# Two MLP products in one program, statistics and row steps in other slots: a two-layer cross-attention kernel on one core

## The chip, the cores and the metric

The kernel runs on one core of a Trainium2 chip. The metric is the device time of one execution in microseconds (us). The engines are named as in the profile: PE is TensorE (its weight loads are listed apart, as PEld), DVE is VectorE, ACT is ScalarE, POOL is GpSimd, and SP is SyncE, which issues the DMA transfers. Each engine runs its own list of instructions in order; semaphores tie the lists together.

## The reference, cut

Eight batches of 100 rows (x, 512 wide) attend to 722 rows of context, in two layers.

```python
def layer0(query, ctx):                                  # 16 heads of 32
    qn, cn = layer_norm(query, g1, b1), layer_norm(ctx, g1, b1)
    Q, K, V = qn @ wq + bq, cn @ wk + bk, cn @ wv + bv
    out = softmax(Q K^T / sqrt(32)) V                     # per batch and head
    x = query + out @ wo + bo
    y = gelu(layer_norm(x, g2, b2ln) @ w1 + b1, approximate=False)    # 512 -> 2048
    return x + y @ w2 + b2                                # 2048 -> 512

def layer1(q, ctx):                                      # 16 heads of 64, no norm ahead
    out = softmax((q Wq) (ctx Wk)^T / 8 - 2) (ctx Wv)
    out = out @ Wfc + q
    return (out - mean(out)) * rsqrt(var(out) + 1e-6) * gamma + beta
```

## The kernel before

Every fp32 operand of a product is kept as two f16 parts, a high and a low one (low = value minus high), and each product is the sum of three of the four part products (PARTS, L50). So whatever feeds a matmul is first cast (the high part, mostly ACT) and then subtracted (the low part, DVE or POOL). Statistics, rows and steps live in 7 row tiles of the 800 rows, five of 128, then 60 and 100 (ROW0, RROWS, L31).

The stages follow each other in time: preparation to about 73 us, layer-0 attention to 531, the up product of the MLP (`mlp_up`, L315) to 605, the down product (`rows_stage`, L132) to 687, layer-1 attention to the end.

**Attention.** It runs in units, one for each batch in layer 0, and each unit has 24 slots: slot j = 6g + t, group g of four heads and t a tile of the context. The tables of class `Slots` (L482) say in which slot each step stands on its engine; every engine walks the same slots, so a table sets the order. `stat` (L500) places the statistics of the next batch's context tiles on DVE (`BN_STATS` L1650 and `BN_AGGR` L1652). `take_max` (L1692) reduces the scores of a head group to their maximum on DVE, and PE's next score product for the maximum (L1119) needs the bank that it frees. `ctx_var` (L1658) then wants all six tiles' statistics. The probabilities are exp on ACT (L1450), the cast to the high part on ACT (L1460) and the low part (L803) on POOL or DVE; PE's product with V (L1174, L1175) reads both parts. `normalise` (L2093 to L2097) divides on POOL.

**Row steps.** While layer 0 still runs, each finished row tile goes through `row_sum`, `row_centre`, `row_final`, `row_hi`, `row_lo` and `row_turn`, at fixed distances ahead (L519) from its base slot (row_base, L515): out-projection plus residual, mean and variance, the second norm, the two parts, and a transpose by PE (L1219). The fifth tile (number EARLY-1 = 4) does so at the very end of layer 0. The tiles 5 and 6 follow inside `mlp_up`.

**Up product.** `mlp_up` makes 32 uses (16 blocks of 128 columns of w1, for each half of the 800 rows): twelve matmuls of 128x400 on PE (L399), GELU on ACT (L411), the high part (L439) and the low part (L441) on DVE. Between them DVE splits weights (L129), and tiles 5 and 6 are summed, normed and split: their last low part is L460, which PE's transpose (L383) waits for.

**Down product.** `rows_stage` is a program of its own, with a barrier ahead. POOL first adds the bias b2 to the seven tiles of the residual (L286). PE then makes each tile's 48 matmuls (L221), DVE adds the product to the residual (L251), ACT casts the high part (L309), DVE makes the low part (L265), PE transposes (L233) two tiles behind its products, and DVE copies the transposes out (L270). SP stores each tile of rows (L205); layer 1 begins when the last store has landed and the barrier is passed.

## Time and profile before

| | |
|---|---|
| median of 3 runs (lowest to highest) | 1460.34 us (1459.22 to 1460.71) |
| the profiled execution, its time | 1459.44 us |
| the profiled execution, its span | 1457.7 us |
| PE busy | 1373.6 us, 94% of the span |
| DVE busy | 876.9 us, 60% |
| ACT busy | 685.7 us, 47% |
| POOL busy | 451.2 us, 31% |

The span runs from the first to the last recorded instruction; the execution's own time holds 1.74 us more. The views used below: *windows* (busy time of each engine in a stretch, with the clock that TensorE was granted as a share of full speed), *waits* (which line of an engine waited for which line of another, in sum), *timeline* (single instructions with their start, their duration and in brackets the idle time of their engine ahead of them with what ended it). PE's share is nearly the whole span, so time is sought in the stretches where PE has nothing to do.

### The profile page before, as it was taken

The page shows a single profiled execution, that of the slowest core. Times are in us where ns is not written, and L with a number is a line of the kernel's source. Part 1 is how long each engine was busy: PE and PEld are TensorE (multiplying, and loading weights), DVE is VectorE, ACT ScalarE, POOL GpSimd, SP SyncE. Part 2 cuts the span into 40 slices and gives each one's busy share as a digit, 9 for nine tenths or more (in the row PEclk, how much of TensorE's full clock was granted, in tenths as well). Part 3 has the DMA queues.
Part 4 walks back from the last instruction along what each step waited for, and adds up shares of the span by engine and source line. Part 5 has one row for each costly group of instructions (what it writes and reads, how often), then busy time and mean ns, then how long its engine had stood idle before and what let it go on. Part 6 is the DMA issues. An engine that isn't in the chain of part 4 may idle for free.

```text
span 1457.7 us, 31567 instructions
## 1 busy us (share of the span) xinstructions
PE 1373.6 (94%) x12865; PEld 876.1 (60%) x12865; DVE 876.9 (60%) x1576; ACT 685.7 (47%) x1322; POOL 451.2 (31%) x493
## 2 busy tenths in 40 slices
PE   6989999999998779999999999999999999999997
PEld 4556666666664545444556666666666666666665
DVE  6768878878877758434435454455554455545565
ACT  3547666767654645221224444444444444444432
POOL 3125566666675731200001111112111111121123
PEclk9999999999999889999999999999999999999999
DMA  8226443444453044132333334123333321423321
GB/s 260 67 69 158 127 128 84 129 122 144 105 136 95 9 138 147 58 109 96 131 80 70 104 70 111 41 52 100 71 103 71 92 60 40 112 65 97 96 72 39
DMA packets 117533, 140.56 MB, mean 96 GB/s; under 512 B 49789, under 2 KB 91789, under 8 KB 115341
## 3 DMA queue, kind: packets, MB, share of 16 engines
q1 hardware_dynamic: 116201, 136.28, 34.5%
q8 instruction: 102, 1.67, 0.5%
q10 hardware_dynamic: 1188, 2.27, 0.5%
q14 instruction: 42, 0.34, 0.1%
HBM read 63.15 MB, written 21.35 MB: 58 GB/s over the span
## 4 chain that ended last, share of the span: by engine, by line
PE 47%; DVE 3%; issue 1%; ACT 1%; POOL 0%; POOLq 0%; ACTq 0%; DVEq 0%
PE attn_p_proj L1097 17%; PE attn_p_proj L1092 14%; PE attn_p_max L1119 3%; PE attn_p_sc L1314 2%; PE attn_p_sc L1150 2%; PE attn_p_sc L1149 2%; PE attn_p_pv L1178 1%; PE attn_p_proj L1241 1%; PE attn_p_pv L1177 1%; PE attn_p_pv L1179 1%; DVE attn_nmax L1692 1%; PE attn_p_max L1241 1%; DVE attn_knat L1725 1%; ACT attn_probs L1460 1%; ACT attn_knat L1489 0%
## 5 line engine op out<-in xcount | busy, mean ns | idle before, releaser
L803 POOL TENSOR_TENSOR attn_probs<-kernel_w_first,attn_probs 128x400 f16<-128x400 f32 x96 | 90.6, 944 | 673.4 <-ACT attn_probs L1460 673.4
L1692 DVE TENSOR_REDUCE attn_nmax<-attn_p_max 100x1 f32<-100x722 f32 x250 | 226.1, 904 | 120.1 <-PE attn_p_max L1119 117.6
L1097 PE MATMUL attn_p_proj<-kv_w_v,attn_ctxT 128*128 128x512 f16 (+1 forms) x1152 | 264.3, 379 | 0.0
L1450 ACT ACTIVATE kernel_w_first<-attn_p_sc,attn_score_bias 128x400 f32<-128x400 f32 x192 | 113.5, 591 | 307.9 <-PE attn_p_sc L1150 307.9
L1092 PE MATMUL attn_p_proj<-attn_ctxT,kv_w_k 128*128 128x361 f16 x1536 | 249.1, 317 | 4.1 <-DVE attn_knat L1725 3.5
L803 POOL TENSOR_TENSOR attn_probs<-attn_p,attn_probs 128x400 f16<-128x400 f32 x186 | 201.6, 1089 | 156.7 <-ACT attn_probs L1460 151.4
L1092 PEld LDWEIGHTS attn_p_proj<-attn_ctxT,kv_w_k 128*128 128x128 f16 x1536 | 144.6, 97 | 88.6 <-DVE attn_knat L1725 9.7
L1097 PEld LDWEIGHTS attn_p_proj<-kv_w_v,attn_ctxT 128*128 128x128 f16 (+1 forms) x1152 | 110.3, 101 | 111.0
L1450 ACT ACTIVATE attn_p<-attn_p_sc 128x400 f32<-128x400 f32 x192 | 96.1, 501 | 147.9 <-PE attn_p_sc L1146 143.3
L1097 PE MATMUL attn_p_proj<-l_w_v,attn_ctxT 128*128 128x512 f16 (+1 forms) x576 | 133.5, 382 | 1.0 <-DVE attn_vbuf L1731 0.9
L1092 PE MATMUL attn_p_proj<-attn_ctxT,kernel_w_first 128*128 128x361 f16 x768 | 129.2, 319 | 0.0
L1725 DVE SCALAR_TENSOR_TENSOR attn_knat<-attn_p_proj,attn_knat 128x361 f16<-128x361 f32 x128 | 68.3, 534 | 70.1 <-ACT attn_knat L1489 69.6
L1731 DVE SCALAR_TENSOR_TENSOR attn_vbuf<-attn_p_proj,attn_vbuf 128x512 f16<-128x512 f32 x96 | 66.2, 690 | 63.3 <-ACT attn_vbuf L1498 61.6
L1460 ACT CAST attn_probs<-kernel_w_first 128x400 f16<-128x400 f32 x192 | 98.8, 515 | 0.0
L1460 ACT CAST attn_probs<-attn_p 128x400 f16<-128x400 f32 x192 | 98.7, 518 | 0.0
L1092 PEld LDWEIGHTS attn_p_proj<-attn_ctxT,kernel_w_first 128*128 128x128 f16 x768 | 72.3, 98 | 38.6 <-issue 1.8
L1150 PE MATMUL attn_p_sc<-kernel_w_first,attn_kstack_b 72*128 72x100 f16 (+1 forms) x768 | 94.0, 208 | 0.0
L1149 PE MATMUL attn_p_sc<-kv_w 128*128 128x100 f16 (+1 forms) x768 | 93.5, 208 | 0.0
L803 DVE TENSOR_TENSOR attn_probs<-kernel_w_first,attn_probs 128x400 f16<-128x400 f32 (+1 forms) x96 | 55.2, 575 | 62.7 <-ACT attn_probs L1460 62.7
L1097 PEld LDWEIGHTS attn_p_proj<-l_w_v,attn_ctxT 128*128 128x128 f16 (+1 forms) x576 | 56.0, 102 | 58.1 <-issue 1.8
L1489 ACT ACTIVATE attn_knat<-attn_p_proj 128x361 f16<-128x361 f32 x128 | 60.6, 473 | 62.5 <-PE attn_p_proj L1092 62.5
L1177 PE MATMUL attn_p_pv<-attn_vbuf,attn_probs 128*128 128x65 f16 (+1 forms) x768 | 83.7, 193 | 0.0
(259 smaller groups left out, 2590.1 us busy)
## 6 DMA issues: line engine op xcount, KB each, us to landing
kv_w<-attn_knat SPq DMA_DIRECT2D x128, 180.5 KB, 3.3
attn_kstack<-attn_knat SPq DMA_DIRECT2D x192, 90.2 KB, 2.2
ctx_turned<-attn_ctxT SPq DMA_DIRECT2D x8, 1444.0 KB, 7.7
attn_ctxT<-ctx_turned SPq DMA_DIRECT2D x8, 1444.0 KB, 8.7
attn_kstack_b<-attn_knat SPq DMA_DIRECT2D x64, 180.5 KB, 3.6
attn_c<-in_ctx_dram SPq DMA_DIRECT2D x35, 256.0 KB, 3.4
kv_w_v<-in_L_xattn_w_dram SPq DMA_DIRECT2D x7, 1024.0 KB, 5.3
q_parts<-attn_probs SPq DMA_DIRECT2D x16, 200.0 KB, 2.5
```

The source lines that it names most:

```text
L803: eng.tensor_tensor(probs[:r, g % 2, 1, t, :HG * SQ], p32[:r, t % 3, :], probs[:r, g % 2, 0, t, :HG * SQ], ALU.subtract).then_inc(p_lo_mad ...
L1092: last = pe.matmul(bank[:, :HALF], w_k[:, wa, k, c0 + m * P:c0 + (m + 1) * P], ctxT[:, cpar, ca, k, n * HALF:(n + 1) * HALF], **flags)
L1097: last = pe.matmul(bank[:r, :], ctxT[:, cpar, ca, k, P * t:P * t + r], w_v[:, wa, k, c0:c0 + E], **flags)
L1149: pe.matmul(out, kstack[0][:, par, h, P * t:P * t + r], qstack[0][:, par, h, :], start=True, stop=False)
L1150: last = pe.matmul(out, kstack[1][:MR + 2 * HG, par, h, P * t:P * t + r], qstack[1][:MR + 2 * HG, par, h, :], start=False, stop=True)
L1177: pe.matmul(p_pv[:, o:o + OC], ph, v[:, :OC], start=first, stop=False)
L1450: act.activation(p32[:r, t % 3, :], p_sc[:r, t % 2, :HG * SQ], ACT.Exp, bias=bias_col[:r, 0:1] if score_bias else 0.0).then_inc(exp_made, 1)
L1460: act.copy(probs[:r, g % 2, 0, t, :HG * SQ], p32[:r, t % 3, :]).then_inc(p_hi_made, 1)
L1489: act.activation(knat[:, m, 0, cols], src, ACT.Identity, scale=1.0 / WS).then_inc(k_hi_made, 1)
L1692: dve.tensor_reduce(nmax[:SQ, hh:hh + 1], max_banks(u, g, hh)[:SQ, :, :HALF], AX.XY, ALU.max, negate=True).then_inc(max_made, 1)
L1725: dve.scalar_tensor_tensor(knat[:, m, 1, cols], p_proj[:, a % 2, :HALF], 1.0 / WS, knat[:, m, 0, cols], ALU.mult, ALU.subtract).then_inc(p ...
L1731: dve.scalar_tensor_tensor(vbuf[:r, par, t, :, DK + 1:], p_proj[:r, use(u, a) % 2, :].rearrange("p (h d) -> p h d", d=DK), rstd[:r, par, t ...
```

## The change

It has five parts.

1. `mlp_up` and `rows_stage` become one program, `mlp`: no barrier between the two products. PE goes from its 32nd use straight into the down products, with waits for the parts of hT. Weights for layer 1 are staged in two buffers that are free by then (`next_rooms`).
2. In the down product a tile's transposes stand behind the products of the next tile (before: of the next but one), its low part stands right behind its sum on DVE (`down_lo`; before, one tile later), and the last tile's product is made in two halves of 256 columns, each with its own sum, high part, low part and transposes.
3. POOL's seven additions of b2 follow the norm's last addition inside the up product (before: at the start of the down product).
4. `stat`: the statistics of context tiles 4 and 5 move from slots 13 and 14 to slots 15 and 17, in the six layer-0 units that prepare a next batch inside the loop.
5. At layer 0's end, for row tile 4 alone (`last_row`): `row_sum` one slot earlier, `row_centre` and its power (POOL) one slot earlier, `row_final` and `row_hi` two slots later, and `normalise` of head group 1 of the last batch moves on POOL from slot 20 to slot 23.

```diff
-        self.stat = {0: [0], 5: [1], 11: [2, 3], 13: [4], 14: [5]}
+        self.stat = {0: [0], 5: [1], 11: [2, 3], 15: [4], 17: [5]}
...
+        self.last_row = {2: 1, 3: 2, 4: 6, 5: 6}
...
     def row_tile(self, s, j, ahead):
-        base = (s - self.units + 1) * self.n + j - ahead
-        return self.row_base.index(base) if self.layer == 0 and base in self.row_base else None
+        slot = (s - self.units + 1) * self.n + j
+        for T, base in enumerate(self.row_base if self.layer == 0 else ()):
+            if slot == base + (self.last_row.get(ahead, ahead) if T == EARLY - 1 else ahead):
+                return T
+        return None
...
-                        if g >= 2 and has_scores:
+                        if g >= 2 and has_scores and (s, g) != (U, NG - 1):
                             normalise(s - 1, g - 2)
+                    if layer == 0 and s == U and j == NSLOT - 1:
+                        normalise(s - 1, 1)
...
+        def down_cols(T):
+            if T == RT - 1:
+                return [(slice(E // 2 * i, E // 2 * (i + 1)), row_acc[:, i, :E // 2]) for i in range(2)]
+            return [(slice(0, E), acc[:, T % 4, :])]
...
+            sp.wait_ge(acc_ready, m_tiles + 4)
+            for n in range(2):
+                next_weights.load(sp, n)
+            for T, r in enumerate(RROWS):
+                next_weights.load(sp, 2 + T)
+                sp.wait_ge(down_summed, T + len(down_cols(T)))
+                sp.dma_start(store[ROW0[T]:ROW0[T] + r, :], x1[:r, T]).then_inc(row_stored, 16)
+            sp.wait_ge(row_stored, 16 * RT)
...
+            for i, (r0, r) in enumerate(zip(ROW0, RROWS)):
+                if i == 0:
+                    pe.wait_ge(weight_split.lo_made, len(weight_split.jobs))
+                pe.wait_ge(lo_made, m_tiles if r0 + r <= QHALF else 2 * m_tiles)
+                pe.wait_ge(*((made, 2 * m_tiles - 3 + i) if i < 4 else (down_summed, i - 3)))
...
+            for T in range(RT - 1):
+                down_sum(T, 0, *down_cols(T)[0])
+                if T >= 1:
+                    down_copy(T - 1)
+                down_lo(T, 0, *down_cols(T)[0])
+                next_weights.lo(dve, T)
+            first, second = down_cols(RT - 1)
+            down_sum(RT - 1, 0, *first)
+            down_copy(RT - 2)
+            down_lo(RT - 1, 0, *first)
+            down_sum(RT - 1, 1, *second)
+            down_lo(RT - 1, 1, *second)
+            down_copy(RT - 1)
...
+            pool.wait_ge(x1_loaded, 16)
+            pool.wait_ge(b2_loaded, 16)
+            for T, r in enumerate(RROWS):
+                if T >= EARLY:
+                    pool.wait_ge(centred, nth(T))
+                pool.tensor_tensor(x1[:r, T], x1[:r, T], b2_row[:r], ALU.add).then_inc(down_biased, 1)
```

How the order moves, in three places. In each, the first list is the kernel before and the second the changed kernel; lines differ because the code got shorter.

DVE in the middle of a layer-0 unit, from slot 13 to slot 16 or 17; L1650 and L1652 (then L1557 and L1559) are the statistics, L1692 (L1599) is `take_max`, L1731 (L1638) an evacuation of V, L1708 (L1615) places the maxima.

```order
L1650 BN_STATS attn_stats<-attn_c 128x6
L1652 BN_AGGR attn_mv<-attn_stats 128x2
L1731 SCALAR_TENSOR_TENSOR attn_vbuf<-attn_p_proj,attn_rstd,attn_vbuf 128x16x32
L1692 TENSOR_REDUCE attn_nmax<-attn_p_max 100x1
L1650 BN_STATS attn_stats<-attn_c 82x6
L1652 BN_AGGR attn_mv<-attn_stats 82x2
L1779 COPY kernel_x_parts<-attn_misc 128x8x100
L1731 SCALAR_TENSOR_TENSOR attn_vbuf<-attn_p_proj,attn_rstd,attn_vbuf 128x16x32
L1692 TENSOR_REDUCE attn_nmax<-attn_p_max 100x1
L1699 TENSOR_SCALAR attn_nmax_parts<-attn_nmax 100x4
L1701 SCALAR_TENSOR_TENSOR attn_nmax_parts<-attn_nmax,attn_nmax_parts 100x4
L1708 COPY attn_qstack<-attn_misc 8x400
```

```order
L1638 SCALAR_TENSOR_TENSOR attn_vbuf<-attn_p_proj,attn_rstd,attn_vbuf 128x16x32
L1599 TENSOR_REDUCE attn_nmax<-attn_p_max 100x1
L1686 COPY kernel_x_parts<-attn_misc 128x8x100
L1638 SCALAR_TENSOR_TENSOR attn_vbuf<-attn_p_proj,attn_rstd,attn_vbuf 128x16x32
L1599 TENSOR_REDUCE attn_nmax<-attn_p_max 100x1
L1606 TENSOR_SCALAR attn_nmax_parts<-attn_nmax 100x4
L1608 SCALAR_TENSOR_TENSOR attn_nmax_parts<-attn_nmax,attn_nmax_parts 100x4
L1557 BN_STATS attn_stats<-attn_c 128x6
L1559 BN_AGGR attn_mv<-attn_stats 128x2
L1615 COPY attn_qstack<-attn_misc 8x400
L1638 SCALAR_TENSOR_TENSOR attn_vbuf<-attn_p_proj,attn_rstd,attn_vbuf 128x16x32
L1557 BN_STATS attn_stats<-attn_c 82x6
```

Two `take_max` that stood behind a pair of statistics now stand directly behind their evacuation; the pairs come after the third `take_max` and after the next evacuation.

DVE at the end of layer 0: L803 (then L710) is a low part of probabilities, L1790 to L1796 `row_sum`, L1804 `row_centre`, L1811 `row_final` (L1718), L1816 `row_lo`, L1741 and L1743 take the results of a head group.

```order
L803 TENSOR_TENSOR attn_probs<-attn_p,attn_probs 128x400
L1790 SCALAR_TENSOR_TENSOR attn_ctxT<-attn_p_proj,attn_ctxT 128x512
L1792 BN_STATS attn_stats<-attn_ctxT 128x6
L1794 BN_AGGR attn_mv<-attn_stats 128x2
L1796 TENSOR_SCALAR attn_mid_rstd<-attn_mv 128x1
L1804 SCALAR_TENSOR_TENSOR attn_c<-attn_ctxT,attn_mv 128x512
L803 TENSOR_TENSOR attn_probs<-attn_p,attn_probs 128x400
L1811 SCALAR_TENSOR_TENSOR attn_c<-attn_c,attn_mid_rstd,attn_ctxT 128x512
L1741 COPY attn_pv_sb<-attn_p_pv 100x260
L1743 RECIPROCAL attn_orecip<-attn_pv_sb 100x4
L803 TENSOR_TENSOR attn_probs<-attn_p,attn_probs 82x400
L1816 TENSOR_TENSOR attn_cparts<-attn_c,attn_cparts 128x512
```

```order
L1697 SCALAR_TENSOR_TENSOR attn_ctxT<-attn_p_proj,attn_ctxT 128x512
L1699 BN_STATS attn_stats<-attn_ctxT 128x6
L1701 BN_AGGR attn_mv<-attn_stats 128x2
L1703 TENSOR_SCALAR attn_mid_rstd<-attn_mv 128x1
L710 TENSOR_TENSOR attn_probs<-attn_p,attn_probs 128x400
L1711 SCALAR_TENSOR_TENSOR attn_c<-attn_ctxT,attn_mv 128x512
L710 TENSOR_TENSOR attn_probs<-attn_p,attn_probs 128x400
L1648 COPY attn_pv_sb<-attn_p_pv 100x260
L1650 RECIPROCAL attn_orecip<-attn_pv_sb 100x4
L710 TENSOR_TENSOR attn_probs<-attn_p,attn_probs 82x400
L1718 SCALAR_TENSOR_TENSOR attn_c<-attn_c,attn_mid_rstd,attn_ctxT 128x512
L1723 TENSOR_TENSOR attn_cparts<-attn_c,attn_cparts 128x512
```

`row_sum` moved ahead of a low part, and `row_final` from ahead of the last low part (82x400) to behind it.

POOL in the MLP: L471 (then L368) adds bo to tile 6, L476 and L478 are the second norm's power and its addition for each of the two, L286 (L381) the additions of b2.

```order
L471 TENSOR_TENSOR mlp_x<-mlp_x,kv_w_k 100x512
L476 TENSOR_TENSOR mlp_up_rstd<-mlp_up_rstd,mlp_up_half_power 60x1
L478 TENSOR_TENSOR kv_w_k<-kv_w_k 60x512
L476 TENSOR_TENSOR mlp_up_rstd<-mlp_up_rstd,mlp_up_half_power 100x1
L478 TENSOR_TENSOR kv_w_k<-kv_w_k 100x512
L64 UNCONDITIONAL_BRANCH
L66 ISA
L274 UNCONDITIONAL_BRANCH
L276 MEMSET rows_w_half_power 128x1
L286 TENSOR_TENSOR mlp_x<-mlp_x,mlp_b_row 128x512 x5
L286 TENSOR_TENSOR mlp_x<-mlp_x,mlp_b_row 60x512
L286 TENSOR_TENSOR mlp_x<-mlp_x,mlp_b_row 100x512
```

```order
L368 TENSOR_TENSOR mlp_x<-mlp_x,kv_w_k 100x512
L373 TENSOR_TENSOR mlp_stage_rstd<-mlp_stage_rstd,mlp_stage_half_power 60x1
L375 TENSOR_TENSOR kv_w_k<-kv_w_k 60x512
L373 TENSOR_TENSOR mlp_stage_rstd<-mlp_stage_rstd,mlp_stage_half_power 100x1
L375 TENSOR_TENSOR kv_w_k<-kv_w_k 100x512
L381 TENSOR_TENSOR mlp_x<-mlp_x,mlp_b_row 128x512 x5
L381 TENSOR_TENSOR mlp_x<-mlp_x,mlp_b_row 60x512
L381 TENSOR_TENSOR mlp_x<-mlp_x,mlp_b_row 100x512
```

Between L478 and the additions of b2 stood the end of a program and the start of the next; now nothing stands between them.

## Rows read from the trace of the kernel before

**Rows 1.** Windows: stretch, its length; busy us of five engines (instructions), granted clock, DMA share, GB/s.

```profile
605.30:607.80 2.50, 0.02 (x1) 0.05 (x2) 0.94 (x2) 0.55 (x1) 0.06 (x1) 1.00 0.00 0
```

**Rows 2.** Waits of PE, 0 to 531 us: waiting line, releaser: total us, times, longest.

```profile
PE attn_p_max L1119 <- DVE attn_nmax L1692: 18.8, 31, 1.3
```

**Rows 3.** Timeline, layer-0 units, PE and DVE: start, us, engine, line, [idle before].

```profile
134.80 0.51 PE L1119 MATMUL attn_p_max<-attn_kstack,attn_qstack 96*100 96x361 f16 x2 [0.48 <-DVE attn_nmax L1692]
...
288.84 0.68 DVE L1650 BATCH_NORM_STATS2 attn_stats<-attn_c 128x6 f32<-128x512 f32 x1
289.62 0.18 DVE L1652 BATCH_NORM_AGGREGATE attn_mv<-attn_stats 128x2 f32<-128x6 f32 x1
...
291.30 0.51 PE L1119 MATMUL attn_p_max<-attn_kstack,attn_qstack 96*100 96x361 f16 x2 [1.18 <-DVE attn_nmax L1692]
...
295.59 0.37 DVE L1708 COPY attn_qstack<-attn_misc 8x400 f16<-8x400 f16 x1 [1.15 <-PE attn_misc L1127]
298.01 0.89 DVE L1692 TENSOR_REDUCE attn_nmax<-attn_p_max 100x1 f32<-100x722 f32 x1
299.50 0.48 PE L1119 MATMUL attn_p_max<-attn_kstack,attn_qstack 96*100 96x361 f16 x2
```

**Rows 4.** Timeline, end of layer 0: ACT, POOL, DVE, PE.

```profile
518.36 0.50 ACT L1450 ACTIVATE attn_p<-attn_p_sc 82x400 f32<-82x400 f32 x1 [0.99 <-POOL attn_probs L803]
520.87 0.62 ACT L1521 CAST attn_cparts<-attn_c 128x512 f16<-128x512 f32 x1 [1.60 <-DVE attn_c L1811]
521.39 0.52 ACT L1460 CAST attn_probs<-attn_p 82x400 f16<-82x400 f32 x1
521.95 1.43 POOL L2095 TENSOR_TENSOR attn_osum<-attn_osum,attn_orecip 100x128 f32<-100x128 f32 x1
519.32 1.52 DVE L1811 SCALAR_TENSOR_TENSOR attn_c<-attn_c,attn_mid_rstd,attn_ctxT 128x512 f32<-128x512 f32 x1
522.44 0.68 DVE L1816 TENSOR_TENSOR attn_cparts<-attn_c,attn_cparts 128x512 f16<-128x512 f32 x1
522.62 0.22 PE L1174 MATMUL attn_p_pv<-attn_vbuf,attn_probs 128*128 128x65 f16 x1 [5.69 <-DVE attn_probs L803]
```

**Rows 5.** Windows of TensorE's clock at layer 0's end and at the up product's start.

```profile
520.00:522.00 2.00, 0.00 (x0) 0.00 (x0) 1.41 (x4) 1.04 (x2) 0.74 (x3) 0.72 0.00 0
522.00:524.00 2.00, 1.39 (x26) 1.42 (x27) 1.12 (x2) 0.00 (x1) 1.83 (x2) 0.50 0.00 0
534.00:535.00 1.00, 1.00 (x6) 0.48 (x5) 0.00 (x0) 0.00 (x0) 0.00 (x0) 0.74 1.04 397
```

**Rows 6.** Timeline, end of the rows stage; narrow matmuls in layer 1; SP's last wait.

```profile
675.83 6.64 PE L221 MATMUL rows_w_acc<-mlp_w,mlp_hT 128*100 128x512 f16 x30
682.51 0.69 DVE L251 SCALAR_TENSOR_TENSOR mlp_x<-rows_w_acc,mlp_x 100x512 f32<-100x512 f32 x1 [5.44 <-PE rows_w_acc L221]
685.61 0.57 DVE L270 COPY kernel_x_parts<-rows_w_tr 128x800 f16<-128x800 f16 x1 [0.30 <-PE rows_w_tr L233]
1443.95 2.82 PE L1241 MATMUL attn_p_max<-kernel_w_qo,kernel_x_parts 128*100 128x256 f16 x24
...
SPq L64 <- DMA layer_out<-mlp_x: 2.2, 1, 2.2
```

**Rows 7.** Timeline, DVE and PE in the up products, and POOL in the rows stage.

```profile
542.66 1.43 DVE L439 CAST mlp_hT<-mlp_up_out 128x400 f16<-128x400 f32 x1
564.04 1.47 DVE L460 TENSOR_TENSOR kv_w_k<-kv_w_k 60x512 f16<-60x512 f32 x1 [0.21 <-ACT kv_w_k L424]
569.43 0.69 DVE L460 TENSOR_TENSOR kv_w_k<-kv_w_k 100x512 f16<-100x512 f32 x1
570.03 0.36 DVE L439 CAST mlp_hT<-mlp_up_out 128x400 f16<-128x400 f32 x1
570.17 0.53 PE L383 MATMUL mlp_up_tr<-kernel_ident,kv_w_k 100*128 100x100 f16 x8
607.92 8.59 POOL L286 TENSOR_TENSOR mlp_x<-mlp_x,mlp_b_row 128x512 f32<-128x512 f32 x7
```

More of the change, by code:

```diff
@@ L103, with __init__ @@
 class WeightSplit:
-    def __init__(self, sc, jobs, rooms=()):
-        self.jobs = list(jobs)
-        if self.jobs:
-            self.w32 = list(rooms) + [sc.sb(f"w32_{i}", [P, ET, E]) for i in range(2 - len(rooms))]
-            self.loaded = [sc.sem(f"w_loaded{i}") for i in range(2)]
-            self.hi_made, self.lo_made = sc.sem("w_hi_made"), sc.sem("w_lo_made")
+    def __init__(self, sc, name, jobs, rooms):
+        self.jobs, self.w32 = list(jobs), list(rooms)
+        self.loaded = [sc.sem(f"{name}_loaded{i}") for i in range(2)]
+        self.hi_made, self.lo_made = sc.sem(f"{name}_hi_made"), sc.sem(f"{name}_lo_made")
     def load(self, sp, n):
@@ L315, in mlp_up, with mlp @@
-def mlp_up(nc, ident16, x_d, x1_d, xT, w_o, w_first, w, m_tiles, x1, b2_row, bias_col, scale, outT, vectors, b2_d, split, room, split_rooms):
+def mlp(nc, ident16, x_d, x1_d, xT, w_o, w_first, w, w2, m_tiles, x1, b2_row, bias_col, scale, hT, vectors, b2_d, store, split, room, split_rooms,
+        next_split, next_rooms):
     kt = xT.shape[2]
     late = range(EARLY, RT)
-    with Scope(nc, "mlp_up") as sc:
+    with Scope(nc, "mlp_stage") as sc:
         out32 = sc.sb("out32", [P, 3, QHALF])
@@ L331, in mlp_up @@
         parts = {T: (f16_row(2 * (i % 2)), f16_row(2 * (i % 2) + 1)) for i, T in enumerate(late)}
-        weight_split = WeightSplit(sc, split, split_rooms)
+        weight_split = WeightSplit(sc, "w", split, split_rooms)
+        next_weights = WeightSplit(sc, "next", next_split, next_rooms)
+        hi, lo = sc.sb("hi", [P, 3, E], F16), sc.sb("lo", [P, 3, E], F16)
         acc = sc.ps("acc", [P, 4, 512])
@@ L384, in turn, with row_turn @@
                 last.then_inc(turned, 1)
+            def row_turn(T, n_lows, ks):
+                r = RROWS[T]
+                pe.wait_ge(row_lo_made, n_lows)
+                if T >= 2:
+                    pe.wait_ge(row_copied, T - 1)
+                for a, part in enumerate((hi, lo)):
+                    for k in ks:
+                        last = pe.transpose(row_tr[T % 2][:, a, k, :r], part[:r, T % 3, k * P:(k + 1) * P], ident16[:r, :r])
+                if ks[-1] == ET - 1:
+                    last.then_inc(row_turned, 1)
             for u, (m, n) in enumerate(uses):
@@ L403, in _ @@
                     turn(turn_at[u])
+            for i, (r0, r) in enumerate(zip(ROW0, RROWS)):
[3 more added lines that the diff above has]
+                pe.wait_ge(*((made, 2 * m_tiles - 3 + i) if i < 4 else (down_summed, i - 3)))
+                for part, (cols, bank) in enumerate(down_cols(i)):
+                    n = 0
+                    for k in range(m_tiles):
+                        for a, b in PARTS:
+                            last = pe.matmul(bank[:r], hT[:, a, k, r0:r0 + r], w2[:, b, k, cols], start=(n == 0), stop=(n == 3 * m_tiles - 1))
+                            n += 1
+                    last.then_inc(down_ready, 1)
+                    if i >= 1 and part == 0:
+                        row_turn(i - 1, i, range(ET))
+            row_turn(RT - 1, RT, range(ET // 2))
+            row_turn(RT - 1, RT + 1, range(ET // 2, ET))
         @blk.scalar
@@ L431, in _ @@
                     weight_split.hi(act, side[u])
+            act.wait_ge(weight_split.lo_made, len(weight_split.jobs))
+            for T, r in enumerate(RROWS):
+                for i, (cols, _bank) in enumerate(down_cols(T)):
+                    act.wait_ge(down_summed, T + i + 1)
+                    if T >= 3:
+                        act.wait_ge(row_turned, T - 2)
+                    act.copy(hi[:r, T % 3, cols], x1[:r, T, cols]).then_inc(row_hi_made, 1)
+                next_weights.hi(act, T)
         @blk.vector
```

202 lines of the change are left out of this document (26 added, 176 removed).

## The prediction

> **What bounds the kernel now.** The shares come first: PE is busy for 94% of the span, so time is won or lost only where PE stands still, and an edit counts by what it does to PE's next start. Four places bear on this change. The windows by stage show one between the up and the down product: 2.50 us in which PE works 0.02 us, at full clock [rows 1]. The waits of PE show `take_max` on DVE as its commonest releaser: 31 waits, 18.8 us [rows 2]. The timeline of a layer-0 unit shows which instructions stand ahead of such a `take_max` [rows 3], and that of layer 0's end shows one wait of 5.69 us [rows 4]. The end of the rows stage is a chain from the last sum to the last copy, then a barrier [rows 6]. The fifth place is one where PE does not wait now: in the up product DVE is the busiest engine after PE, and the transpose of tile 6 starts at 570.17, right as DVE's low part L460 ends (569.43 + 0.69 = 570.12) [rows 7]. There the chain has no slack at all, and the change puts POOL work beside it.
>
> The sum is made against the profiled execution, 1459.44 us; the median of the runs shown, 1460.34, is 0.90 above, and I add that at the end.
>
> **Boundary of the products: -2.5.** The barrier, and PE's wait for the new program to begin, go [rows 1]. PE's first down products read parts made long before; the parts of the second half of hT are wanted only by the fourth tile, some 30 us of products later. DVE's last low part, weights and copies lie beside these products. Little is unknown here: -2.3 to -2.5.
>
> **Rows tail: +0.2.** Two things lengthen it. The 96 narrow matmuls: 24 of 256 columns took 2.82 us and 30 of 512 took 6.64 [rows 6], so 96 x 0.1175 - 48 x 0.221 = +0.7, or +0.3 when I take the drain of the last matmul (some 0.15) out of both rows. And two tiles' transposes now stand ahead of the last product: 8 of 100 columns cost 0.53 [rows 7], so about 0.7 for a 128-row and a 60-row tile. The last sum thus starts about 1.0 later than 682.51; it is a half, an estimated 0.42 instead of 0.69, and ends near 683.9 instead of 683.2. What follows it on DVE, ACT and PE gets shorter by halves (before: to 685.61 + 0.57 = 686.18). But the store of the rows follows the sum too, and SP waited 2.2 for its landing after everything else it had to do [rows 6]: with the issue some 2.5 after the sum, it landed near 685.7, with 0.5 to spare. Now it lands near 686.4 and is last: +0.2. Bounds 0 to +1.0. The low part that follows its sum directly waits for ACT's cast; behind it on DVE stands only a weight split, which nobody awaits here. I price it at nothing, and if that cover fails PE's bank is still three tiles away.
>
> **End of layer 0: -2.3.** Before, PE waits until 522.62 for the last low part; its cast on ACT, 521.39, stands behind `row_hi`, 520.87, which waited 1.60 for `row_final` on DVE, 519.32 [rows 4]. The exponential ahead, 518.36, waited 0.99 for POOL, where a normalisation stood ahead of a low part. With the normalisation and the two row steps behind, the exponential can start near 517.4, the cast ends near 519.0, the low part near 519.6, and PE starts up to 2.9 sooner. But the row chain does not shrink with it: `row_final` starts near 519.6 and takes 0.75 to 1.52, then `row_hi` 0.62 and `row_lo` 0.68, which end at 521.7 to 522.5 instead of 522.44 + 0.68 = 523.1. PE's last transposes need that: it wins 0.6 to 1.4. PE's clock adds something. It was granted 1.00 until about 520.9 and 0.50 after (the window 520:522 has 0.72, the next 0.50) [rows 5], that is 3.95 us into the wait; a shorter wait keeps PE at the higher of its two levels, and the products that are left, at half rate before, win up to 1.8 us. The ends are -1.2 and -3.5; I take the middle, -2.3.
>
> **Statistics: -3.0.** In a unit DVE holds the pair of statistics (0.68 and 0.18, at 288.84) ahead of an evacuation and the third `take_max`, and PE waits 1.18 at 291.30 for it [rows 3]. Without the pair `take_max` is 0.87 sooner. The tile-4 pair in its new slot fits into DVE's idle 1.15 ahead of 295.59 [rows 3]. The tile-5 pair does not: it keeps the first `take_max` of the next group at 298.01, so that PE's following product, which comes 0.87 sooner than 299.50, has to wait until about 298.9. That gives 0.3 back. So 0.57 in each of five units; the first of the six waited only 0.48 [rows 3] and gives about 0.2: together -3.0. Bounds: if all but a tenth per unit comes back, -0.5; if nothing does, 5 x 0.87 + 0.48 = -4.8.
>
> **POOL's additions of b2: +4.3, and part of a slow clock.** Alone the seven take 8.59 us, 1.23 each [rows 7]. Now they start near 565, when POOL's last norm addition ends, and DVE is then at its densest. What the two do to each other is in the trace: beside a POOL addition of the same kind DVE's cast took 1.43 instead of 0.36, and the low part L460 for tile 5 took 1.47 instead of 0.69 [rows 7]; POOL in its turn took 1.43 for a small product beside two DVE subtractions [rows 4]. So one waits for the other's whole instruction, 1.07 per meeting. Between 565.5 and tile 6's L460 DVE has six instructions: cast, subtraction, weight split, cast, subtraction, L460. If POOL enters ahead of each, DVE loses 6 x 1.07 = 6.4; if only ahead of the casts, 2.1. In between, POOL gets in wherever DVE first waits for its own result, that is, between a cast and its subtraction too: four times, 4.3. I take this, since a POOL product waited through two DVE subtractions in a row at 521.95 to 522.44 [rows 4], which speaks against entry at every instruction. L460 has no slack, so PE waits 4.3 at the transpose of tile 6. Its clock fell after 3.95 of idleness [rows 5]. When it falls it comes back late: after the restart near 531.3 it stayed at half until 534.5 (the window 534:535 has 0.74), which costs half of 3.2, 1.6. A wait of 4.3 stands at that edge, so half of it, 0.8, is counted.
>
> The Trainium skill speaks against this part of the change: "SBUF — State Buffer", section "Who interferes with whom", says that DVE and GpSimd share a pair of ports under an exclusive lock, that a DVE instruction with two SBUF inputs meets a GpSimd instruction that reads SBUF, and that the later one is blocked for the whole of the other. The trace agrees (1.43 against 0.36). The rule leaves open how often POOL gets in; by it the sum could be anything from 0 to +6.4 for this term.
>
> **Sum:** -2.5 + 0.2 - 2.3 - 3.0 + 4.3 + 0.8 = -2.5 us: 1459.44 - 2.5 + 0.90 = 1457.8.
>
> **The rivals.** *The additions bind little* (B). If DVE keeps its place when it has work queued, POOL's adds fall into DVE's gaps and PE waits 0 to 2.1. For it: POOL's wait at 521.95 [rows 4]. Against it: two DVE instructions that were held up in this very stage [rows 7]. Sum -7.6 to -5.5: 1452.7 to 1454.9, middle 1453.8. *The additions outweigh everything* (C), the other side: POOL enters ahead of every DVE instruction, PE waits 6.4 and restarts at half clock, 6.4 + 1.6 = 8.0 against 7.6 won: 1460.8. It decides as soon as wait and clock are over 7.6; with the statistics and layer 0's end at their low bounds (3.6 less) it is 1464.3. For it: the cast at 542.66 was held up although it stood queued behind another DVE instruction. *The statistics come back* (D): slot 17 stands ahead of `ctx_var` and of the next group's `take_max`, so the waiting moves from the third to the first; the term is -0.5 instead of -3.0: 1460.3.
>
> **How the numbers follow.** A, the sum, 45%: 1457.0 (clock holds) to 1458.7 (clock falls). B 30%, C 15%, D 10%. What a measurement of this kernel can tell from no change is about 0.2%, 2.9 us: faster means under 1457.4. B lies wholly there, and of A two fifths: 0.30 + 0.18, with a little for C and D where another term is large: 0.50. Slower, over 1463.3, is C at its low bounds and a little of D: 0.07. The rest, 0.43, is within. The range reaches from B with some of the far bounds of layer 0's end and the statistics, 1452.0, to C with a part of its low ones, 1462.0; outside stay about 15%.
>
> **What would show it.** In the changed profile: no wait of PE between the products; the third `take_max` wait of a unit shrunk to 0.3 and a new one of some 0.3 at the first; PE's wait at layer 0's end under 3 us at full clock, followed by one for `row_lo`; DVE casts of over 1.4 us between 565 and 574 and one PE wait of about 4 at the transpose of tile 6 (2 or less speaks for B, over 6 for C); the store's landing last ahead of layer 1. I am wrong if that PE wait is absent, if the statistics' waits stay whole, or if the clock after 574 is granted otherwise than the length of the wait says.

## The result, and the profile after

The changed kernel takes 1463.56 us (median of 20 runs, 1461.70 to 1465.91) beside 1460.86 us for the kernel before in the same comparison (20 runs, 1459.01 to 1463.27). The ratio is 1.0018, with a 95% interval of 1.0012 to 1.0024: it is slower by 2.7 us, where 2.5 us less were forecast. The profiled execution has a span of 1460.8 us (before: 1457.7).

Four landmarks in the two timelines, all of them starts on PE, show where the time went:

| | before, us | after, us | of the stretch that ends here, us |
|---|---|---|---|
| first up product | 531.26 | 528.87 | -2.39 |
| first down product | 607.78 | 610.61 | +5.22 |
| first product of layer 1 | 687.10 | 690.45 | +0.52 |
| end of the span | 1457.7 | 1460.8 | -0.25 |

So the gains are there, and more than all of them is lost in the up product. The first difference is layer 0's end to within 0.1 us: when the last maxima of layer 0 are placed, at 510.08 and 509.97, the two stand nearly level. By 114 us the changed kernel had come 1.4 behind, where nothing has been moved yet, and at 456 us the kernel before lost 1.65 to a slow clock (last section). These are its rows after the change, DVE and POOL first, as a timeline (start, us, engine, line; L328 is the low part that was L460, L307 and L309 the high and low parts of hT, L127 a weight split, L381 the additions of b2), and then PE, which transposes at L216:

```profile
562.03 1.47 DVE L328 TENSOR_TENSOR kv_w_k<-kv_w_k 60x512 f16<-60x512 f32 x1 [0.20 <-ACT kv_w_k L284]
563.43 1.43 DVE L307 CAST mlp_hT<-mlp_stage_out 128x400 f16<-128x400 f32 x1
564.89 1.53 DVE L309 TENSOR_TENSOR mlp_hT<-mlp_stage_out,mlp_hT 128x400 f16<-128x400 f32 x1
566.34 3.35 DVE L127 SCALAR_TENSOR_TENSOR mlp_w<-kv_w_v,mlp_w 128x2048 f16<-128x2048 f32 x1
569.62 1.42 DVE L307 CAST mlp_hT<-mlp_stage_out 128x400 f16<-128x400 f32 x1
571.08 1.52 DVE L309 TENSOR_TENSOR mlp_hT<-mlp_stage_out,mlp_hT 128x400 f16<-128x400 f32 x1
572.52 1.75 DVE L328 TENSOR_TENSOR kv_w_k<-kv_w_k 100x512 f16<-100x512 f32 x1
562.92 12.74 POOL L381 TENSOR_TENSOR mlp_x<-mlp_x,mlp_b_row 128x512 f32<-128x512 f32 x7
574.32 0.85 PE L216 MATMUL mlp_stage_tr<-kernel_ident,kv_w_k 100*128 100x100 f16 x8 [6.20 <-DVE kv_w_k L328]
570.00:572.00 2.00, 0.00 (x0) 0.00 (x0) 1.97 (x2) 0.00 (x0) 2.00 (x2) 0.61 0.53 81
576.00:578.00 2.00, 2.00 (x10) 0.99 (x9) 1.93 (x6) 1.84 (x2) 0.00 (x0) 0.68 0.00 0
```

Before, a cast took 0.36 and the low part of tile 6 0.69 [rows 7]. Now all six instructions between 563.43 and 574.27 take 0.9 to 1.1 longer (1.43, 1.53, 3.35, 1.42, 1.52, 1.75), POOL's seven additions fill the same time (12.74 instead of 8.59), and PE waits 6.20 us for the low part of tile 6. The last two rows are windows: the granted clock is 0.61 in 570:572, so it fell at about 570.4, and 0.68 in 576:578, so it came back at about 577.3. PE restarted at 574.32; some 3.0 us at half clock cost 1.5.

The boundary does what was forecast. PE's rows there, to compare with [rows 1]:

```profile
608.75 2.02 PE L243 MATMUL mlp_stage_acc<-kernel_x_parts,kv_w 128*128 128x400 f16 x11
610.61 0.59 PE L257 MATMUL mlp_stage_acc<-mlp_w,mlp_hT 128*128 128x512 f16 x2
```

The down product (L257) follows the last up product (L243) with no idle time in brackets; the wait of 2.5 us is gone. The end of the rows stage, beside [rows 6]:

```profile
686.36 0.42 DVE L335 SCALAR_TENSOR_TENSOR mlp_x<-mlp_stage_row_acc,mlp_x 100x256 f32<-100x256 f32 x1 [4.37 <-PE mlp_stage_row_acc L257]
688.13 0.57 DVE L345 COPY kernel_x_parts<-mlp_stage_tr 128x800 f16<-128x800 f16 x1 [0.45 <-PE mlp_stage_tr L226]
687.74 0.26 PE L226 MATMUL mlp_stage_tr<-kernel_ident,mlp_stage_hi 100*128 100x100 f16 x2 [1.24 <-DVE mlp_stage_lo L340]
690.45 4.77 PE L1221 MATMUL attn_p_sc<-kernel_x_parts,kv_w 128*128 128x400 f16 x19 [2.36 <-PEq L67]
...
SPq L64 <- DMA layer_out<-mlp_x: 2.2, 1, 2.2
```

The last copy ends at 688.70, and PE starts 1.75 later, where it was 0.92 before: the chain is no longer last, the store of the last rows is (its sum ends at 686.78, PE starts 3.67 after that). From the first down product to layer 1 it is 79.84 us instead of 79.32: 1.0 more in the products, 0.5 less behind them.

The end of layer 0, beside [rows 4] (L1081 the product with V, L1126 the transposes of row tile 4, L1718 `row_final`, L710 low parts), and the clock beside [rows 5]:

```profile
518.43 0.99 DVE L710 TENSOR_TENSOR attn_probs<-attn_p,attn_probs 82x400 f16<-82x400 f32 x1 [0.48 <-ACT attn_probs L1367]
519.35 0.73 DVE L1718 SCALAR_TENSOR_TENSOR attn_c<-attn_c,attn_mid_rstd,attn_ctxT 128x512 f32<-128x512 f32 x1
519.52 0.21 PE L1081 MATMUL attn_p_pv<-attn_vbuf,attn_probs 128*128 128x65 f16 x1 [3.23 <-DVE attn_probs L710]
521.52 0.71 PE L1126 MATMUL attn_misc<-kernel_ident,attn_cparts 128*128 128x128 f16 x5 [0.52 <-DVE attn_cparts L1723]
519.00:520.00 1.00, 0.48 (x10) 0.51 (x11) 1.00 (x2) 0.00 (x0) 1.00 (x1) 0.62 0.00 0
```

PE waits 3.23 instead of 5.69 and then 0.52 for the row chain. The transposes start at 521.52 instead of 523.90.

And a layer-0 unit, beside [rows 2] and [rows 3] (L1599 is `take_max`, L1557 and L1559 the statistics, L1565 `ctx_var`, L1026 PE's product for the maximum):

```profile
PE attn_p_max L1026 <- DVE attn_nmax L1599: 17.7, 37, 1.3
...
291.62 0.51 PE L1026 MATMUL attn_p_max<-attn_kstack,attn_qstack 96*100 96x361 f16 x2 [0.33 <-DVE attn_nmax L1599]
297.71 0.68 DVE L1557 BATCH_NORM_STATS2 attn_stats<-attn_c 82x6 f32<-82x512 f32 x1
298.48 0.18 DVE L1559 BATCH_NORM_AGGREGATE attn_mv<-attn_stats 82x2 f32<-82x6 f32 x1
298.94 0.17 DVE L1565 TENSOR_SCALAR attn_var<-attn_mv 128x6 f32<-128x6 f32 x1 [0.28 <-DVE attn_mv L1559]
299.60 0.89 DVE L1599 TENSOR_REDUCE attn_nmax<-attn_p_max 100x1 f32<-100x722 f32 x1
300.55 0.51 PE L1026 MATMUL attn_p_max<-attn_kstack,attn_qstack 96*100 96x361 f16 x2 [0.57 <-DVE attn_nmax L1599]
```

The third maximum's wait is 0.33 instead of 1.18, as forecast. But a wait of 0.57 stands at the next group, and DVE idles 0.28 ahead of `ctx_var`, which waits for the pair right before it. In all PE waits 17.7 us for `take_max` in 37 waits, where it was 18.8 in 31.

### The profile page after: what moved, and what is told of

It reads as the page before. It is cut to its first block, busy times and chain, and to the rows that moved or that the text cites. A ratio compares the mean times of both kernels' runs of the same rounds, so it can differ in the third digit from the quotient of the medians.

```text
span 1460.8 us, 31651 instructions
## 1 busy us (share of the span) xinstructions
PE 1376.4 (94%) x12913; PEld 880.9 (60%) x12913; DVE 885.9 (61%) x1578; ACT 686.1 (47%) x1323; POOL 457.2 (31%) x492
## 4 chain that ended last, share of the span: by engine, by line
PE 47%; DVE 3%; issue 1%; ACT 1%; POOL 0%; POOLq 0%; DVEq 0%; ACTq 0%
PE attn_p_proj L1004 17%; PE attn_p_proj L999 14%; PE attn_p_max L1026 3%; PE attn_p_sc L1221 2%; PE attn_p_sc L1057 2%; PE attn_p_sc L1056 2%; PE attn_p_pv L1085 1%; PE attn_p_proj L1148 1%; PE attn_p_pv L1084 1%; PE attn_p_pv L1086 1%; DVE attn_nmax L1599 1%; PE attn_p_max L1148 1%; DVE attn_knat L1632 1%; ACT attn_probs L1367 1%; ACT attn_knat L1396 0%
## 5 line engine op out<-in xcount | busy, mean ns | idle before, releaser
L710 POOL TENSOR_TENSOR attn_probs<-kernel_w_first,attn_probs 128x400 f16<-128x400 f32 x96 | 90.6, 944 | 717.3 <-ACT attn_probs L1367 717.3
L1599 DVE TENSOR_REDUCE attn_nmax<-attn_p_max 100x1 f32<-100x722 f32 x250 | 226.1, 904 | 119.4 <-PE attn_p_max L1026 116.8
L710 POOL TENSOR_TENSOR attn_probs<-attn_p,attn_probs 128x400 f16<-128x400 f32 x186 | 202.7, 1094 | 153.7 <-ACT attn_probs L1367 148.1
L1638 DVE SCALAR_TENSOR_TENSOR attn_vbuf<-attn_p_proj,attn_vbuf 128x512 f16<-128x512 f32 x96 | 66.3, 690 | 63.3 <-ACT attn_vbuf L1405 61.6
L710 DVE TENSOR_TENSOR attn_probs<-kernel_w_first,attn_probs 128x400 f16<-128x400 f32 (+1 forms) x96 | 55.2, 575 | 62.7 <-ACT attn_probs L1367 62.7
```

The lines of the kernel that those rows point to most:

```text
L710: eng.tensor_tensor(probs[:r, g % 2, 1, t, :HG * SQ], p32[:r, t % 3, :], probs[:r, g % 2, 0, t, :HG * SQ], ALU.subtract).then_inc(p_lo_mad ...
L1599: dve.tensor_reduce(nmax[:SQ, hh:hh + 1], max_banks(u, g, hh)[:SQ, :, :HALF], AX.XY, ALU.max, negate=True).then_inc(max_made, 1)
L1638: dve.scalar_tensor_tensor(vbuf[:r, par, t, :, DK + 1:], p_proj[:r, use(u, a) % 2, :].rearrange("p (h d) -> p h d", d=DK), rstd[:r, par, t ...
```

## The experiments

Four readings were told apart (the expectations number some of them as theories). *Turns* (1): POOL's early additions and DVE's instructions take turns, and the chain to tile 6's transpose pays for each. *Merged* (2): something else in the merged program holds PE. *Statistics come back*: the pair in slot 17 delays the next group as much as its leaving slot 13 helped the last. And the forecast's own terms.

**The additions held back.** The changed kernel, with one wait more:

```diff
             pool.wait_ge(b2_loaded, 16)
+            pool.wait_ge(acc_ready, 2 * m_tiles)
             for T, r in enumerate(RROWS):
```

> The changed kernel with POOL's seven additions of b2 held back until PE has finished the up products. Theory 1 (the additions and DVE take turns, one for one, ahead of the transpose of tile 6): the wait of 6.2 us there and the restart at half clock go, 7 to 8 us less than the changed kernel, so about 1455.5 to 1456.5, some 0.3% under the kernel before. Theory 2 (the wait there comes from something else in the merged program, such as the loads for layer 1 or the moved waits): the wait of PE stays over 4 us and the time stays near 1463. The additions then run in 8.6 us ahead of the first down sum, as in the kernel before, so neither theory expects a new wait of DVE for them.

Measured: 1456.12 us (before: 1461.01), ratio 0.997 (0.9958 to 0.9981). The first down product starts 74.18 us after the first up product, instead of 81.74, and at the transpose of tile 6 PE no longer waits. Turns holds, merged falls: 7.4 us of the changed kernel's time lie in the place of seven additions (1463.56 less 1456.12; 7.0 by the two ratios).

**The additions early, alone.** The kernel before, with the additions at the end of POOL's list in `mlp_up` and `bias=b2_row` taken from `rows_stage`. Here the additions send no signal:

```diff
+            pool.wait_ge(x1_loaded, 16)
+            pool.wait_ge(b2_loaded, 16)
+            for T, r in enumerate(RROWS):
+                if T >= EARLY:
+                    pool.wait_ge(centred, nth(T))
+                pool.tensor_tensor(x1[:r, T], x1[:r, T], b2_row[:r], ALU.add)
...
-                rows_stage(nc, "rows_w2", ident16, None, w=w2p, lhs=[hT], res=x1, bias=b2_row, keep=x1, store=x2_d, xT=x_parts,
+                rows_stage(nc, "rows_w2", ident16, None, w=w2p, lhs=[hT], res=x1, keep=x1, store=x2_d, xT=x_parts,
```

> The kernel before with this one part of the change: POOL's additions of b2 stand behind the norm's last addition in the up product, and the two products stay two programs. Theory 1 (turns one for one): PE waits about 6.2 us at the transpose of tile 6 and the up product gets 7.5 to 8 us longer, in all about 1468. The forecast's reading (POOL only gets in where DVE waits for itself): 4.3 us of wait, about 1466. Theory 2 (the merged program does it): no wait there, 1460.5 to 1461.

Measured: 1467.27 us, ratio 1.0053 (1.0039 to 1.0066). One row of DVE, and a line of PE's waits (line, releaser, total, times, longest):

```profile
574.36 1.75 DVE L460 TENSOR_TENSOR kv_w_k<-kv_w_k 100x512 f16<-100x512 f32 x1
...
PE mlp_up_tr L383 <- DVE kv_w_k L460: 6.9, 2, 6.2
```

The same 6.2 us stand in a kernel that has nothing else of the change, and DVE's six instructions take as long as in the changed kernel (1.43, 1.53, 3.35, 1.42, 1.52 and 1.75). The two runs show it from both sides.

**The statistics alone.** The kernel before with the new table:

```diff
-        self.stat = {0: [0], 5: [1], 11: [2, 3], 13: [4], 14: [5]}
+        self.stat = {0: [0], 5: [1], 11: [2, 3], 15: [4], 17: [5]}
```

> The kernel before with the statistics of context tiles 4 and 5 in slots 15 and 17 alone. The forecast's term: 0.57 us per unit are kept, 3.0 us less in all, 1457.8. The other theory (all comes back at the next head group, because ctx_var behind the pair waits for its result and delays the next maximum): the third maximum's wait of PE falls from 1.18 to 0.33, new waits of 0.3 to 0.8 stand at the next group's, the period of a unit changes by -0.35 to +0.15, and the total by less than 1 us: 1460 to 1461.

Measured: 1460.68 us, ratio 1.0001 (0.9992 to 1.0010): no change that the runs can tell, between 1.2 less and 1.5 more. PE's two waits of the unit at 290, one released by the third maximum and one by the next group's first:

```profile
290.10 0.51 PE L1119 MATMUL attn_p_max<-attn_kstack,attn_qstack 96*100 96x361 f16 x2 [0.32 <-DVE attn_nmax L1692]
299.03 0.51 PE L1119 MATMUL attn_p_max<-attn_kstack,attn_qstack 96*100 96x361 f16 x2 [0.58 <-DVE attn_nmax L1692]
```

0.85 of the third wait are gone, but the placing of the next group's maxima, which marks the pace of the units, stands where it stood: against the kernel before, that place comes 0.5 later within the first of the six units, 0.34 sooner in each of the next two, 0.07 sooner in the fourth and 0.15 later in each of the last two, which makes 0.05 in all.

**The end of layer 0 alone.** The kernel before with the `last_row` table and the moved `normalise`:

```diff
+        self.last_row = {2: 1, 3: 2, 4: 6, 5: 6}
...
-                        if g >= 2 and has_scores:
+                        if g >= 2 and has_scores and (s, g) != (U, NG - 1):
                             normalise(s - 1, g - 2)
+                    if layer == 0 and s == U and j == NSLOT - 1:
+                        normalise(s - 1, 1)
```

> The kernel before with the steps of row tile 4 and the normalisation at the end of layer 0 moved, alone. The forecast's term is -2.3 us (PE's wait of 5.69 falls to about 3.2, one of some 0.5 for row_lo follows): about 1458.5. A rival: the gain is given back by the clock, which falls a little earlier or later in the same stretch: within 0.8 us of the kernel before.

Measured: 1458.88 us, ratio 0.9986 (0.9977 to 0.9994), 2.1 us less. The forecast's term holds.

**Additions in halves.** The changed kernel, the early additions cut in two:

```diff
-                pool.tensor_tensor(x1[:r, T], x1[:r, T], b2_row[:r], ALU.add).then_inc(down_biased, 1)
+                for c in (slice(0, E // 2), slice(E // 2, E)):
+                    last = pool.tensor_tensor(x1[:r, T, c], x1[:r, T, c], b2_row[:r, c], ALU.add)
+                last.then_inc(down_biased, 1)
```

> The changed kernel with each of the seven additions of b2 cut into two of 256 columns, in the same early place. Theory 1 (POOL gets one instruction in ahead of each of DVE's six, so the price is six times the length of one POOL instruction): the wait of PE at the transpose of tile 6 falls from 6.2 to 3.0 to 3.8 us, the clock may hold, 2.5 to 4.5 us less than the changed kernel: 1459 to 1461. Theory 3 (POOL holds on until its work is through, so the price is POOL's whole work up to there): the wait stays at 5.5 to 7 us and the time at 1463 to 1464.

Measured: 1464.60 us, ratio 1.0020 (1.0011 to 1.0029); nine of its ten runs lie between 1463.79 and 1465.34, one at 1460.28. Theory 1 misses in this form. Three rows of its timeline, DVE, POOL and PE, and a window with POOL's count (us, then busy us and instructions of POOL):

```profile
561.14 7.60 DVE L328 TENSOR_TENSOR kv_w_k<-kv_w_k 60x512 f16<-60x512 f32 x1 [0.20 <-ACT kv_w_k L284]
568.67 0.88 DVE L307 CAST mlp_hT<-mlp_stage_out 128x400 f16<-128x400 f32 x1
562.03 12.66 POOL L382 TENSOR_TENSOR mlp_x<-mlp_x,mlp_b_row 128x256 f32<-128x256 f32 x14
568.79 0.43 PE L216 MATMUL mlp_stage_tr<-kernel_ident,kv_w_k 60*128 60x60 f16 x5 [6.87 <-DVE kv_w_k L328]
562.10:568.10 6.00, 6.00 (x9) 0.83 0.00 0
```

One DVE subtraction, tile 5's low part, took 7.60 us while POOL ran some nine halves of 0.68 in a row; from then on they took turns (a cast of 0.88 instead of 0.36). PE's wait of 6.87 us is now at tile 5's transpose. So turns are not a rule of the two engines: who gets in depends on something else.

**Halves with a pause.** The same, but each half sends a signal, and POOL waits for it before it issues the next:

```diff
-                dve.wait_ge(down_biased, T + 1)
+                dve.wait_ge(down_biased, 2 * T + 2)
...
-                pool.tensor_tensor(x1[:r, T], x1[:r, T], b2_row[:r], ALU.add).then_inc(down_biased, 1)
+                for i, c in enumerate((slice(0, E // 2), slice(E // 2, E))):
+                    if i:
+                        pool.wait_ge(down_biased, 2 * T + 1)
+                    pool.tensor_tensor(x1[:r, T, c], x1[:r, T, c], b2_row[:r, c], ALU.add).then_inc(down_biased, 1)
+                pool.wait_ge(down_biased, 2 * T + 2)
```

> The changed kernel with each early addition of b2 cut into two of 256 columns, and POOL waiting for each to end before it issues the next, where the run with halves alone had nine halves in a row while one subtraction of DVE was held for 7.6 us. If POOL kept its place because its next instruction was ready at once: now DVE gets in after every half, its instructions are 0.5 to 0.6 us longer each, PE waits 2.8 to 3.8 us at the transpose of tile 6, 1459 to 1461. If the shorter instruction alone is the cause: a subtraction of DVE over 5 us long again, PE waits over 5.5 us, 1463 to 1465.

Measured: 1459.93 us, ratio 0.9995 (0.9985 to 1.0004). The same place on DVE, and PE's waits:

```profile
561.24 1.47 DVE L328 TENSOR_TENSOR kv_w_k<-kv_w_k 60x512 f16<-60x512 f32 x1 [0.20 <-ACT kv_w_k L284]
562.64 0.88 DVE L307 CAST mlp_hT<-mlp_stage_out 128x400 f16<-128x400 f32 x1
563.55 0.99 DVE L309 TENSOR_TENSOR mlp_hT<-mlp_stage_out,mlp_hT 128x400 f16<-128x400 f32 x1
564.46 2.81 DVE L127 SCALAR_TENSOR_TENSOR mlp_w<-kv_w_v,mlp_w 128x2048 f16<-128x2048 f32 x1
569.02 1.21 DVE L328 TENSOR_TENSOR kv_w_k<-kv_w_k 100x512 f16<-100x512 f32 x1
...
PE mlp_stage_tr L216 <- DVE kv_w_k L328: 3.7, 2, 3.0
```

DVE now gets in after every half: 0.88, 0.99 and 2.81 instead of 0.36, 0.57 and 2.29, the longest wait is 3.0 us, and the price is that of six half additions. So the run of nine can be broken up; by what is not shown. The pause came together with a signal from every half, where in the run with halves alone every second one did. And DVE got in ahead of the first half already, which follows the norm's addition at once in both runs: tile 5's low part took 1.47 here and 7.60 there. That POOL's next instruction is ready is thus not enough to keep DVE out. A signal is not needed to let it in either: the whole additions of the run with them early, alone, send none, and took turns. Why nine halves kept their place stays open.

**The additions behind the transpose.** The changed kernel, POOL waiting for `turned` (2) instead of for the end of the up products:

```diff
             pool.wait_ge(b2_loaded, 16)
+            pool.wait_ge(turned, 2)
             for T, r in enumerate(RROWS):
```

> The changed kernel with the additions of b2 held back only until PE has begun the transpose of tile 6, so that they still meet DVE's casts and subtractions in the up product. Theory 1 with slack (PE runs some four uses, 8 us, ahead of the low part that it needs by then, and the seven additions cost DVE about 7.5 us): casts and subtractions of 1.4 to 1.5 us in a row, but no wait of PE over 1 us, and the time of the kernel with the additions held back to the end, 1456 to 1457. Theory 4 (what counts is that they meet DVE at all): 1459 to 1464.

Measured: 1455.20 us, ratio 0.9959 (0.9945 to 0.9973). DVE and POOL meet as much as ever:

```profile
569.76 1.45 DVE L307 CAST mlp_hT<-mlp_stage_out 128x400 f16<-128x400 f32 x1
575.61 3.35 DVE L127 SCALAR_TENSOR_TENSOR mlp_w<-kv_w_v,mlp_w 128x2048 f16<-128x2048 f32 x1
569.71 11.72 POOL L382 TENSOR_TENSOR mlp_x<-mlp_x,mlp_b_row 128x512 f32<-128x512 f32 x7 [5.91 <-PE mlp_stage_tr L216]
```

POOL takes 11.72 us for its seven, DVE's casts 1.45, and PE has no wait that the kernel with the additions held back does not have (the longest is 0.7, at tile 5's transpose). The same meeting costs nothing here; in the changed kernel it cost time ahead of tile 6's transpose, where the chain had no slack.

**The old statistics, in the better kernel.** The changed kernel with the additions held back, and `stat` as it was before:

```diff
+            pool.wait_ge(acc_ready, 2 * m_tiles)
...
-        self.stat = {0: [0], 5: [1], 11: [2, 3], 15: [4], 17: [5]}
+        self.stat = {0: [0], 5: [1], 11: [2, 3], 13: [4], 14: [5]}
```

> The changed kernel with the additions held back to the end of the up products and the statistics in their old slots 13 and 14. If the moved statistics bring nothing, as the run with them alone says: the same as with them, 1456 to 1457. If they bring the forecast's 3.0 us in this kernel: 1459.

Measured: 1455.83 us, ratio 0.9960 (0.9947 to 0.9972), as with the new table (1456.12): again no gain from it.

**Statistics in slots 14 and 15.** The same kernel with

```diff
-        self.stat = {0: [0], 5: [1], 11: [2, 3], 15: [4], 17: [5]}
+        self.stat = {0: [0], 5: [1], 11: [2, 3], 14: [4], 15: [5]}
```

> The changed kernel with the additions held back to the end of the up products and the statistics of tiles 4 and 5 in slots 14 and 15 (old: 13 and 14, changed: 15 and 17). Slot 15 lies in DVE's idle time of 1.15 us ahead of placing the maxima, and nothing then stands behind the third evacuation. Theory: the third maximum comes 0.85 sooner in five units and nothing comes back at the next group, because ctx_var no longer waits for a pair right ahead of it: 3.5 to 4.5 us less than with 15 and 17, so 1451.5 to 1453. Rival (the gain comes back wherever the pairs stand, since DVE is the bound of the unit): 1455.5 to 1457.

Measured: 1451.43 us, ratio 0.9933 (0.9920 to 0.9947), 4.4 to 4.7 us less than with either other table. A unit of it on DVE, and the sum of PE's waits:

```profile
289.06 0.89 DVE L1600 TENSOR_REDUCE attn_nmax<-attn_p_max 100x1 f32<-100x722 f32 x1
293.48 0.68 DVE L1558 BATCH_NORM_STATS2 attn_stats<-attn_c 82x6 f32<-82x512 f32 x1
294.46 0.37 DVE L1616 COPY attn_qstack<-attn_misc 8x400 f16<-8x400 f16 x1
296.10 0.16 DVE L1566 TENSOR_SCALAR attn_var<-attn_mv 128x6 f32<-128x6 f32 x1
296.72 0.89 DVE L1600 TENSOR_REDUCE attn_nmax<-attn_p_max 100x1 f32<-100x722 f32 x1
...
PE attn_p_max L1027 <- DVE attn_nmax L1600: 14.5, 31, 1.3
```

The pair of tile 5 (293.48) takes the place of DVE's idle time ahead of placing the maxima, `ctx_var` (296.10) follows with no idle time in brackets, and PE's waits for `take_max` fall from 18.8 to 14.5 us. A unit is shorter by some 0.85 in each of five units than in the kernel before.

**The last tile in one piece.** The kernel of the run before, its last row tile's down product made as one of 512 columns:

```diff
         def down_cols(T):
-            if T == RT - 1:
-                return [(slice(E // 2 * i, E // 2 * (i + 1)), row_acc[:, i, :E // 2]) for i in range(2)]
             return [(slice(0, E), acc[:, T % 4, :])]
...
-            row_turn(RT - 1, RT, range(ET // 2))
-            row_turn(RT - 1, RT + 1, range(ET // 2, ET))
+            row_turn(RT - 1, RT, range(ET))
...
```

> The kernel with the additions held back and the statistics in slots 14 and 15, and with the last row tile's down product in one piece of 512 columns (its sum, parts and transposes too). From the profiles so far the narrow halves and the earlier transposes make the products 1.0 us longer and the end 0.5 us shorter. Theory: the products lose 0.3 us, the last store starts 0.3 us later after its sum, and the stretch from the first down product to layer 1 stays at 79.5 to 80.1 us (79.8 with halves): the time stays within 0.5 us of the kernel with halves, 1451 to 1452. Rival: the longer chain of low part, eight transposes and copy ends after the store and the stretch grows to 80.5 or more: 1452 to 1453.

Measured: 1449.49 us, ratio 0.9924 (0.9912 to 0.9937). From the first down product (598.47) to layer 1:

```profile
673.65 0.69 DVE L332 SCALAR_TENSOR_TENSOR mlp_x<-mlp_stage_acc,mlp_x 100x512 f32<-100x512 f32 x1 [5.44 <-PE mlp_stage_acc L255]
676.34 0.57 DVE L342 COPY kernel_x_parts<-mlp_stage_tr 128x800 f16<-128x800 f16 x1 [0.62 <-PE mlp_stage_tr L224]
677.95 7.25 PE L1216 MATMUL attn_p_sc<-kernel_x_parts,kv_w 128*128 128x400 f16 x32 [1.65 <-PEq L67]
```

79.48 us instead of 79.84 with halves. The last copy ends at 676.91 and PE starts 1.04 later, so copy and store end nearly together. So the halves brought nothing in this stretch. The time was expected at 1451 to 1453 and came out below, but the two kernels cannot be told apart by their ratios, 0.9933 (0.9920 to 0.9947) with halves and 0.9924 (0.9912 to 0.9937) without. Of the 1.9 us between the medians this stretch explains 0.4; the rest is not explained by an edit: in the profiles the one with halves had lost 1.2 us more by 114 us, where both are the same. Both versions are the fastest here, 9.9 and 11.8 us under the kernel before of their own comparisons.

## Why the prediction was wrong

Term by term, forecast and measured:

| term | forecast, us | measured, us | from |
|---|---|---|---|
| boundary | -2.5 | -2.5 | PE's wait between the products, 2.5 before, is gone |
| rows tail | +0.2 (0 to +1.0) | +0.5 | 79.84 beside 79.32 |
| end of layer 0 | -2.3 (-1.2 to -3.5) | -2.1 (-0.9 to -3.4) | the run with it alone |
| statistics | -3.0 (-0.5 to -4.8) | 0 (+1.5 to -1.2) | the run with them alone |
| additions, with the clock | +5.1 (0 to +8.0) | +7.4 | the changed kernel beside the one with them held back |
| sum | -2.5 | +3.3 | (the ratio of the changed kernel gives +2.7) |

- *The additions.* The mechanism and its place were right, and the price per meeting too: 1.07 forecast, 0.9 to 1.1 measured. The step that failed is the choice of four meetings out of two to six, made because a POOL product had once waited through two DVE subtractions at 521.95. There were six. The two were the second one of [rows 4] and this one ahead of it:

```profile
521.95 0.57 DVE L803 TENSOR_TENSOR attn_probs<-attn_p,attn_probs 82x400 f16<-82x400 f32 x1 [0.56 <-ACT attn_probs L1460]
```

  That POOL product had to wait for the signal of the one before it, and the seven additions don't wait for one another; whether this makes the difference no run shows. Of the rows that the prediction quotes for the meeting, 1.43 against 0.36 is a cast's, with one input; the instruction with two inputs, as in the rule beside it, is tile 5's low part, 1.47 against 0.69 [rows 7]. Rival C named the outcome: 6.4 forecast, 6.2 measured, and the clock fell as there: 1.5 of 1.6. It was given 15%, and the prediction's own sign for it was a wait of over 6.
- *The statistics.* This term came to nothing, where -3.0 was forecast. The run with it alone leaves +1.5 to -1.2 open, and so the low bound of -0.5 too; by the placing of the maxima it makes 0.05 more, which lies outside the bounds. The step that failed is that the tile-5 pair "keeps the first `take_max` of the next group at 298.01": it doesn't keep it. Behind the pair stands `ctx_var`, which waits 0.28 for the pair's result and then pushes the copy, the reciprocal and the maximum: `take_max` stood 0.4 later than that reckoning, and the wait behind it grew to 0.57 instead of 0.3, in the later units to 0.83. Rival D said this with `ctx_var` by name, at 10%; I had taken C and D as alternatives, and both came true. C with the statistics and layer 0's end at their low bounds was worked out as well, at 1464.3, and left outside the range.
- *The end of layer 0.* Right in size, and not by its whole reasoning. `row_final` took 0.73, near its low end. But I expected a shorter wait to keep the clock; it fell at about 519.2 (0.62 in 519:520), 2.9 us into a wait that began at 516.29 (519.52 less 3.23), and stood at half over the products behind it. The gain came without the clock: the transposes, which wait for the row chain, started 2.4 earlier.
- *The clock.* The sentence "Its clock fell after 3.95 of idleness" was read from one fall. In the up product it fell 2.3 us into the wait.
- *The tail.* The store became the last, as forecast; its price came out at 1.0 more in the products less 0.5 behind them.
- *The chances.* C's and D's prices were independent of one another, and times above 1463.3, C's at its low bounds and a little of D's, had 0.07 in all. That is where the range failed: 1463.56 lies above 1462.0.

## What to carry to other kernels

A step moved off the critical engine's path must be priced on the engines that it now runs beside: when POOL's additions run beside DVE's instructions, count every DVE instruction between the new start and the next deadline, and take the full count as the likely one; the halves show that it can be more. Hold such work back until the deadline has passed (one wait brought 7.4 us here); meeting the other engine cost nothing where there was slack. And of a step moved on a crowded engine, look at what follows it in its new place: if that waits for the step's result, the time comes back there. Here the slot with idle time ahead of it was the one that paid, 0.85 per unit.
